# Sharing visits, banks and copies between query and output pieces in a one-core Perceiver layer

## The chip, the cores and the metric

The kernel runs on one core of one Trainium2 chip. The metric is the device time of one launch in microseconds (us). Lower is better.

## The reference, cut to what matters

Sixteen batches of 64 tokens (width 256) attend with 16 heads over 1601 context rows each. Query and output projections work on numbers rounded to eight bits with a scale per row. A retention block and a gated mixture of 16 experts follow. Each block adds to `x`.

```python
q = w8a8_linear(layernorm(x), wq, bq)              # 16 heads of 16
k, v = cond @ wk.T + bk, cond @ wv.T + bv          # cond: (16, 1601, 256)
attn = softmax(q @ k.T / sqrt(16) + mask)          # (16, 16, 64, 1601)
x = x + w8a8_linear(attn @ v, wo, bo)
x = x + retention(layernorm(x))                    # group norm over each head, silu gate, W_O
x = x + experts(layernorm(x))                      # 4 of 16 experts by softmax, one shared
```

## The kernel before, in words

**Tiles and turns.** Tokens form eight tiles of 128 rows, two batches each. A tile has 16 turns (`u`), each for one table of probabilities, 128 rows (two heads by 64 tokens) by 1601 keys. Turns 0 to 7 belong to one batch, 8 to 15 to the next. `n = 16 * i + u` counts turns over the whole attention part, 0 to 127. `ENDS` is 120: from there on (the last batch) no keys or values remain to be projected.

**One turn on TensorE** (`tile` in the tensor block): `turn(i, u, 0)` and `turn(i, u, 1)`, four transposes each of the probabilities into the banks `turned0` and `turned1`; `keys` (6 matmuls) for the next batch; `values` (12 matmuls), which is absent in turns 0 and 8; `turn(i, u, 2)` and `turn(i, u, 3)`, five transposes into the same two banks, once they have been copied out; `scores` for a later turn (12 matmuls, 32 rows each); then, in some turns only, a *visit*: `tokens`, `front_pe` or `query_pe`; then `pv` of the turn before (32 small matmuls).

**The copies.** Group 1 of the transposes is copied out by VectorE (`turned_out`, L931), groups 0, 2 and 3 by ScalarE (L806). In the last batch VectorE has groups 0 and 2, ScalarE 1 and 3. Semaphores `s_ta` and `s_td` count them. ScalarE also takes the exponential of one table in each turn (L797), the high part of the keys, and the copies of values and of `pv`. VectorE also takes the low part of the keys (L273), and adds the mask to the scores with a running minimum (`masked`, L917).

**Query pieces.** The query of tile `i + 1` is made in tile `i`: row norm and rounding on VectorE in parts (`query_dve` 1 in turn 0, 2 in turn 1, 3 in turn 3, 0 of tile `i + 2` in turn 9), a power on GpSimd (`query_pool`), and three TensorE steps (`query_pe`) in turns 2, 3 and 6. The step of turn 3 leaves through VectorE (L434). Before its keys, turn 4 waits for that, since keys use the bank. **Output pieces** of tile `i - 1` (`front_pe`) are made in turns 8, 10 and 14; VectorE's parts of them (`front_dve`) are in turns 4, 5, 11 and 13. All use the bank `bank_v[(u + 1) % 2]`, which `pv` uses two turns later in its rotation.

**The start.** `start()` of each engine splits weights and context into high and low parts, quantizes `wq` and `wo`, makes the query of tile 0, keys and values of batch 0, and the first scores. GpSimd's in-order queue has `query_pool(pool, 1)` ahead of the splits for batch 1.

**Run-out.** Retention is 15 steps in which eight tiles follow each other (`steps(...)`: a number is by how many steps a part is behind). `ret_values` and `head_turned` both write the bank `kv_proj` (`bank_z`), so `ret_values(t)` waits for `ht_affine` of `t - 2`. From step 8 no new tile enters. Then come 25 expert slices, a loop.

## Time and profile before

| | |
|---|---|
| runs, us | 1095.57, 1098.36, 1102.57 (median 1098.36) |
| profiled execution, us | 1107.11, with a span of 1105.3 |
| TensorE / VectorE / ScalarE / GpSimd busy, us | 1045.7 / 697.5 / 632.6 / 395.8 |
| granted TensorE clock, mean share | 0.981 |

The span runs from the first to the last instruction. "Busy" of TensorE counts matmuls in the pipe, not work at its peak, so two turns with the same busy share can differ in length; the starts of the same operation in successive turns measure a turn.

### The profile page before, as it was taken

What the parts mean: (1) busy time and instruction counts of PE and PEld (TensorE: products, weight loads), DVE (VectorE), ACT (ScalarE), POOL (GpSimd) and SP (SyncE); (2) the same over time, 40 slices, a digit from 0 to 9 for tenths busy, and PEclk for the clock granted to TensorE, in tenths of its full rate; (3) what the DMA queues carried; (4) which work ended last, traced back from release to release, by engine and by line L of the source; (5) the groups of instructions that cost most, each with busy time, mean ns of one, the idle gap of its engine ahead of it and who ended that gap; (6) DMA issues with size and microseconds to landing.
All of it is one profiled execution on the core that took longest, in us unless ns stands there. A gap on an engine that the chain in (4) does not pass through costs nothing. (4 is left out here: it accounts for less than half of the span.)

```text
span 1105.3 us, 30512 instructions
## 1 busy us (share of the span) xinstructions
PE 1045.7 (95%) x11938; PEld 911.0 (82%) x11938; DVE 697.5 (63%) x1854; ACT 632.6 (57%) x1235; POOL 395.8 (36%) x424
## 2 busy tenths in 40 slices
PE   3999999999999999999999999998888989999998
PEld 3788988988888898888889889896566778888887
DVE  6666666676666666666666675676467355555555
ACT  2567676776776777777676777766324232232322
POOL 3334325243250533415234251401325534344441
PEclk9999999999999999999999999999899699999999
DMA  7213203031130302303033030202200004333431
GB/s 212 61 31 91 71 22 91 2 96 51 42 95 2 91 25 73 77 17 96 7 86 79 19 91 2 67 2 71 63 1 2 1 4 137 117 112 100 115 118 57
DMA packets 37777, 69.01 MB, mean 62 GB/s; under 512 B 4864, under 2 KB 29184, under 8 KB 37648
## 3 DMA queue, kind: packets, MB, share of 16 engines
q1 hardware_dynamic: 37648, 67.23, 22.2%
q8 instruction: 88, 1.44, 0.5%
q14 instruction: 41, 0.34, 0.1%
HBM read 66.11 MB, written 1.11 MB: 61 GB/s over the span
## 5 line engine op out<-in xcount | busy, mean ns | idle before, releaser
L917 DVE CUSTOM_DVE_ANT_0 probs<-scores,mask 128x384 f32<-128x384 f32 (+1 forms) x384 | 200.6, 572 | 131.7 <-PE attn_out L583 77.4
L604 PE MATMUL turned<-ident_f,probs 128*128 128x128 f32 (+1 forms) x1664 | 233.3, 278 | 16.7 <-ACT probs_t L806 8.9
L797 ACT ACTIVATE probs<-probs,neg_max 128x1601 f32<-128x1601 f32 x128 | 208.4, 1628 | 0.0
L604 PEld LDWEIGHTS turned<-ident_f,probs 128*128 128x128 f32 (+1 forms) x1664 | 182.6, 141 | 31.1 <-ACT probs_t L806 9.6
L806 ACT ACTIVATE probs_t<-turned 128x512 f32<-128x512 f32 x376 | 167.5, 481 | 17.3 <-PE turned L604 17.3
L509 POOL TENSOR_TENSOR out_masked<-out_copied,group 128x512 f32<-128x512 f32 x32 | 33.3, 1040 | 273.3 <-ACT out_copied L813 273.3
L1318 PE MATMUL turned<-x_high,wgu_parts 128*128 128x512 f32 x400 | 128.9, 404 | 0.7 <-POOL x_low L1624 0.6
L209 POOL TENSOR_TENSOR ctx_parts<-ctx_raw,ctx_parts 128x768 fp32r<-128x768 f32 x64 | 115.1, 1799 | 19.8 <-ACT ctx_parts L850 15.0
L931 DVE COPY probs_t<-turned 128x512 f32<-128x512 f32 x136 | 93.8, 690 | 17.5 <-PE turned L604 14.9
L1582 ACT ACTIVATE acts_high<-gated 128x512 fp32r<-128x512 f32 x50 | 31.6, 632 | 112.2 <-DVE gated L1471 102.4
L237 PE MATMUL kv_proj<-ctx_parts,w_kv 128*128 128x384 f32 (+1 forms) x384 | 86.1, 361 | 2.8 <-DVE o_all L434 1.9
L1318 PEld LDWEIGHTS turned<-x_high,wgu_parts 128*128 128x128 f32 x400 | 73.8, 193 | 15.0 <-POOL x_low L1624 0.7
L248 PE MATMUL kv_proj<-w_kv,ctx_parts 128*128 128x256 f32 (+1 forms) x630 | 84.5, 281 | 0.0
L237 PE MATMUL chain<-ctx_parts,w_kv 128*128 128x384 f32 (+1 forms) x360 | 83.1, 366 | 0.1
L248 PEld LDWEIGHTS kv_proj<-w_kv,ctx_parts 128*128 128x128 f32 (+1 forms) x630 | 81.1, 181 | 1.7
L583 PE MATMUL scores<-keys_hi,queries 32*128 32x384 f32 (+1 forms) x768 | 81.1, 392 | 0.3 <-DVE keys_lo L273 0.3
L1318 PE MATMUL turned<-x_low,wgu_parts 128*128 128x512 f32 x200 | 80.3, 401 | 0.0
L583 PE MATMUL attn_out<-keys_hi,queries 32*128 32x384 f32 (+1 forms) x256 | 80.2, 392 | 0.0
L248 PE MATMUL chain<-w_kv,ctx_parts 128*128 128x256 f32 (+1 forms) x582 | 77.1, 282 | 0.0
L203 POOL CAST ctx_parts<-ctx_raw 128x768 fp32r<-128x768 f32 (+1 forms) x60 | 51.4, 857 | 69.5 <-PE kv_proj L248 51.7
L248 PEld LDWEIGHTS chain<-w_kv,ctx_parts 128*128 128x128 f32 (+1 forms) x582 | 75.0, 188 | 0.0
L917 DVE CUSTOM_DVE_ANT_0 probs<-attn_out,mask 128x384 f32<-128x384 f32 (+1 forms) x128 | 73.0, 570 | 0.0
(232 smaller groups left out, 2009.8 us busy)
## 6 DMA issues: line engine op xcount, KB each, us to landing
ctx_raw<-in_ctx_t SPq DMA_DIRECT2D x48, 384.0 KB, 3.3
mask<-in_mask SPq DMA_DIRECT2D x32, 400.2 KB, 6.2
ctx_raw<-in_ctx_t SPq DMA_DIRECT2D x16, 450.0 KB, 3.8
wgu<-in_w_gu SPq DMA_DIRECT2D x25, 256.0 KB, 3.8
combine_rows<-combine_rows SPq DMA_DIRECT2D x20, 256.0 KB, 3.9
wdn<-in_w_dn SPq DMA_DIRECT2D x25, 128.0 KB, 3.8
...
```

Of the source, the lines that this page charges most:

```text
L203: pool.tensor_copy(cx[c][:, 0], raw[c % 2][:, :, 0:CM[c]]).then_inc(s_hi, 1)
L209: pool.tensor_tensor(cx[c][:, 1], raw[c % 2][:, :, 0:CM[c]], cx[c][:, 0].bitcast(F32), ALU.subtract).then_inc(s_split, 1)
L237: mm = pe.matmul(bank[:, 0:CM[c]], w_kv[:, 0, h, a, m * P:(m + 1) * P], cx[c][:, z, a, :], start=(k == 0), stop=(k == 3 * KC - 1))
L248: mm = pe.matmul(bank[0:rows, C * h:C * (h + 1)], cx[c][:, z, a, at:at + rows], w_kv[:, 1, w, a, :], start=(k == 0), stop=(k == 3 * KC - 1))
L509: pool.tensor_tensor(om[:, :, :, :], oc[m][:, :, :, :], group[:, :].unsqueeze(1).unsqueeze(3).to_broadcast([P, 4, 2, N]), ALU.mult).then_i ...
L583: mm = pe.matmul(bank_4[j][:, 0:CM[c]], qb[s][r, m, z].rearrange("p h n -> p (h n)"), keys_part[r, m, cols], start=(k == 0), stop=(k == 2))
L604: mm = pe.transpose(bank_t[g % 2][0:rows, q * P:(q + 1) * P], sm[(u // 4) % 2][u % 4][:, lt * P:lt * P + rows], ident_f[:, :])
L797: act.activation(sm[m][j][:, :], sm[m][j][:, :], ACT.Exp, bias=nmin[:, m, j:j + 1], scale=-1.0, accum_out=sums[s][:, 4 * m + j:4 * m + j + ...
L806: act.activation(pt[u % 2][0:rows, 4 * g:4 * g + k, :], bank_t[g % 2][0:rows, 0:k * P].rearrange("p (t n) -> p t n", t=k), ACT.Copy).then_ ...
L917: dve.tensor_tensor_reduce(out=sm[m][j][:, CO[c]:CO[c] + CH[c]], in0=bank_4[j][:, 0:CH[c]], in1=mk[s][:, CO[c]:CO[c] + CH[c]], scale=-1.0, ...
L931: dve.tensor_copy(pt[u % 2][:, 4 * g:4 * g + 4, :], bank_t[g % 2][:, :].rearrange("p (t n) -> p t n", t=4)).then_inc(s_td, 1)
L1318: mm = pe.matmul(bank[:, :], wgu_p[b][:, w, g, a, :], x3[:, a, cols], start=(k == 0), stop=(k == 3 * KC - 1))
```

## The change

Query pieces are made for tile `i + 2` and share turns 8, 10 and 14 and the bank (from column `C` on) with the output pieces. Their middle step leaves through ScalarE. Tile 0 still has three visits of its own, in turns 2, 4 and 6, for tile 1. VectorE's parts move to turns 1, 5 and 6. In turns 0 and 8 `scores` stands ahead of `turn` 2 and 3. In turns 7 and 15 group 2 is copied by VectorE. In the last batch group 2 has a bank of its own, `scores` stands between groups 2 and 3, and VectorE copies groups 0 and 1. At the start keys and values come ahead of the query. In the run-out three `head_turned` use other banks, and VectorE's `head_normed` comes ahead of `head_sums`.

```diff
 def copies_act(n):
-    return 3 * n - max(n - ENDS, 0)
+    return 3 * n - min(n, ENDS) // PAIRS - max(n - ENDS, 0)
 def copies_dve(n):
-    return n + max(n - ENDS, 0)
+    return n + min(n, ENDS) // PAIRS + max(n - ENDS, 0)
+def turned_bank(n, u, g):
+    return bank_v[(u + 1) % 2] if n >= ENDS and g == 2 else bank_t[g % 2]
...
 # query_act: step 1 is new on ScalarE; query_dve part 3 (VectorE) is gone
+    elif step == 1:
+        act.activation(o_tile(t), bank[:, at:at + C], ACT.Identity, scale=qsc[:, 1:2]).then_inc(s_qtok, 1)
 # query_dve, part 1
     dve.wait_ge(s_qrs, t + 1)
+    after(dve, s_qtok, t)
...
 # gpsimd, tile
-    if h == 3 and i + 2 < TILES:
+    if h == 1 and i + 2 < TILES:
         query_pool(pool, i + 2)
 # gpsimd, after start
-    query_pool(pool, 1)
 for c in range(NC4):
     split(pool, 1, c)
+    if c == 1:
+        query_pool(pool, 1)
...
 # tensor, turn: waits
 if g == 0:
     pe.wait_ge(s_exp, n + 1)
     if n > ENDS:
+        pe.wait_ge(s_td, copies_dve(n) - 1)
+    elif n and u % PAIRS == 0:
         pe.wait_ge(s_td, copies_dve(n))
...
+elif n >= ENDS:
+    if g == 2:
+        pe.wait_ge(s_oc, n - 1)
+    else:
+        pe.wait_ge(s_td, copies_dve(n) + 2)
...
 # tensor, tile: before keys
-if u == 3 and not last:
-    pe.wait_ge(s_qxit, i + 2)
-if u == 4 and not last:
-    pe.wait_ge(s_qtok, i + 2)
-if u == 7 and not last:
-    pe.wait_ge(s_qset, i + 2)
+if u in (3, 9) and (first or u == 9) and i + 2 < TILES:
+    pe.wait_ge(s_qxit, i + 2 + u // PAIRS)
+if u in (5, 11) and (first or u == 11) and i + 2 < TILES:
+    pe.wait_ge(s_qtok, i + 2 + u // PAIRS)
+if u in (7, 15) and (first or u == 15) and i + 2 < TILES:
+    pe.wait_ge(s_qset, i + 2 + u // PAIRS)
...
-turn(i, u, 2)
-turn(i, u, 3)
-if not (last and hh > 3):
-    scores(i, hh, c)
+if n >= ENDS:
+    turn(i, u, 2)
+    if hh < 4:
+        scores(i, hh, c)
+    turn(i, u, 3)
+elif u % PAIRS == 0:
+    scores(i, hh, c)
+    turn(i, u, 2)
+    turn(i, u, 3)
+else:
+    turn(i, u, 2)
+    turn(i, u, 3)
+    scores(i, hh, c)
...
+if first and u in (2, 4, 6):
+    pe.wait_ge(s_vo, VN * (b + 1) + u % PAIRS)
+    query_pe(pe, 1, u // 2 - 1, bank_v[(u + 1) % 2], C)
-if u in (8, 10, 14) and not first:
+if u in (8, 10, 14):
     ...
+    if n >= ENDS:
+        pe.wait_ge(s_ta, copies_act(n) + 1)
+    if i + 2 < TILES:
+        query_pe(pe, i + 2, step, bank_v[(u + 1) % 2], C)
+    if not first:
+        front_pe(pe, i - 1, step, bank_v[(u + 1) % 2])
-if u in (2, 3, 6) and not last:
-    query_pe(pe, i + 1, {2: 0, 3: 1, 6: 2}[u], bank_v[(u + 1) % 2])
...
 # tensor, start: new order up to the first scores
 weights_turned(0), first_keys(0), first_values(0), query 0, first_keys(4), query 1,
 first_keys(1), query 2, first_values(1), first_keys(5), weights_turned(1), ones x diag, scores(0, 0, 0)
...
 # vector, tile
+if n < ENDS and u % PAIRS == PAIRS - 1:      # after keys_low
+    turned_out(i, u, 2)
-if u in (0, 1, 3) and not last:
-    query_dve(dve, i + 1, {0: 1, 1: 2, 3: 3}[u], bank_v[(u + 1) % 2])
-if u == 9 and i + 2 < TILES:
-    query_dve(dve, i + 2, 0)
+if first and u < 2:
+    query_dve(dve, 1, u + 1)
+if u in (1, 5, 6) and i + 2 < TILES:
+    query_dve(dve, i + 2, {1: 0, 5: 1, 6: 2}[u])
...
 # run-out
+bank_h = [bank_z] * 3 + [bank_a[0], bank_a[0], bank_j[1], bank_z, bank_z]    # head_turned, head_out
 # ret_values(t)
-if t >= 2:
+if t >= 2 and bank_h[t - 2] is bank_z:
     need(pe, "ht_affine", t - 2)
...
+need(pe, "ht_affine", t + 4)      # early_up;  t + 5 in early_down
 # decay of the last pair: all four parts in one step
-steps(..., (0, rotate), (0, front), (3, head_sums), (3, centred), (4, head_normed), (5, residual), (5, moments))
+steps(..., (0, rotate), (0, front), (4, head_normed), (3, head_sums), (3, centred), (5, residual), (5, moments))
```

## Rows read from the trace of the kernel before

**Rows 1.** Busy time by stage: window, us, busy per engine (instructions), granted clock, DMA, GB/s.

```profile
140.30:703.40 563.10, 554.23 (x7296) 491.95 (x7297) 376.88 (x1139) 401.56 (x794) 201.94 (x209) 1.00 0.21 55
749.10:783.10 34.00, 27.25 (x454) 21.61 (x454) 20.39 (x52) 21.20 (x43) 4.32 (x6) 1.00 0.20 62
857.10:877.60 20.50, 19.22 (x155) 16.88 (x153) 6.42 (x17) 3.72 (x9) 12.95 (x13) 0.50 0.01 2
```

**Rows 2.** Timeline, TensorE, 20 to 49 us: start, us, what, [idle before, releaser].

```profile
23.49 0.70 PE L745 MATMUL attn_out<-diag,ones 128*128 128x256 f32 x2 [1.90 <-DVE diag L1015]
...
28.22 0.45 PE L583 MATMUL scores<-keys_hi,queries 32*128 32x384 f32 x3
...
48.66 0.66 PE L237 MATMUL kv_proj<-ctx_parts,w_kv 128*128 128x384 f32 x1 [0.98 <-POOL ctx_parts L209]
```

**Rows 3.** Timeline, GpSimd, 44 to 49 us.

```profile
45.02 0.22 POOL L439 TENSOR_SCALAR q_rstd<-q_mean_var 128x1 f32<-128x1 f32 x1 [9.59 <-DVE q_mean_var L419]
```

**Rows 4.** Timeline, TensorE: turns 2 and 5 begin, fifth tile, then last tile.

```profile
432.12 1.09 PE L604 MATMUL turned<-ident_f,probs 128*128 128x128 f32 x8
...
451.79 1.09 PE L604 MATMUL turned<-ident_f,probs 128*128 128x128 f32 x8
...
713.67 1.09 PE L604 MATMUL turned<-ident_f,probs 128*128 128x128 f32 x8
...
732.07 1.09 PE L604 MATMUL turned<-ident_f,probs 128*128 128x128 f32 x8
```

**Rows 5.** Timeline, TensorE, fifth tile: late in turn 6, and turn 8.

```profile
462.56 0.44 PE L393 MATMUL chain<-ident_f,o_all 128*128 128x128 f32 x2
462.92 0.86 PE L632 MATMUL kv_proj<-probs_t,values 128*32 128x128 f32 x24
...
469.29 1.07 PE L604 MATMUL turned<-ident_f,probs 128*128 128x128 f32 x8 [0.35 <-ACT probs_t L806]
...
471.62 0.77 PE L604 MATMUL turned<-ident_f,probs 128*128 128x128 f32 x5 [0.20 <-ACT probs_t L806]
```

**Rows 6.** Waits of TensorE from 47 to 700 us: total us, times, longest.

```profile
PE turned L604 <- ACT probs_t L806: 7.0, 26, 0.3
```

**Rows 7.** Timeline, VectorE, fifth tile: after the mask in turns 0, 5 and 6.

```profile
427.74 0.51 DVE L423 TENSOR_SCALAR o_all<-o_all,q_mean_var,q_rstd 128x256 f32<-128x256 f32 x1
...
429.48 0.69 DVE L931 COPY probs_t<-turned 128x512 f32<-128x512 f32 x1 [0.17 <-DVE q_scales L426]
...
458.96 0.57 DVE L344 TENSOR_SCALAR o_all<-o_all,front_scales 128x256 f32<-128x256 f32 x1
...
460.25 0.68 DVE L931 COPY probs_t<-turned 128x512 f32<-128x512 f32 x1
...
465.27 0.69 DVE L931 COPY probs_t<-turned 128x512 f32<-128x512 f32 x1
```

**Rows 8.** Timeline, TensorE, fifth tile: second transposes of turns 6 and 7.

```profile
461.10 0.71 PE L604 MATMUL turned<-ident_f,probs 128*128 128x128 f32 x5
...
466.65 0.71 PE L604 MATMUL turned<-ident_f,probs 128*128 128x128 f32 x5
```

**Rows 9.** One line's instructions: count, shortest/median/longest ns.

```profile
L423 DVE TENSOR_SCALAR o_all<-o_all,q_mean_var,q_rstd x8: 504/508/1374, 10.2 to 615.4; 128x256 f32<-128x256 f32 x8
```

**Rows 10.** The page, part 5: busy us, mean ns; idle before, releaser.

```profile
L209 POOL TENSOR_TENSOR ctx_parts<-ctx_raw,ctx_parts 128x768 fp32r<-128x768 f32 x64 | 115.1, 1799 | 19.8 <-ACT ctx_parts L850 15.0
```

**Rows 11.** Waits of TensorE from 749.1 to 783.1 us.

```profile
PE turned L604 <- DVE probs_t L931: 5.5, 8, 1.2
PE turned L604 <- ACT probs_t L806: 1.3, 3, 0.5
```

**Rows 12.** Timeline, GpSimd, run-out: one power.

```profile
850.33 2.91 POOL L1612 TENSOR_TENSOR gn_stats<-gn_stats,power 128x16 f32<-128x16 f32 x1
```

**Rows 13.** Timeline, TensorE, run-out.

```profile
863.66 3.60 PE L1265 MATMUL kv_proj<-ret_v,ret_scores 64*64 64x16 f32 x64 [1.28 <-ACT ret_q_blocks L1559]
...
877.79 0.38 PE L1277 MATMUL kv_proj<-ident_f,retained 128*128 128x128 f32 x2
```

More of the change, by code:

```diff
@@ L377, in load_x, with query_pe @@
                 sp.dma_start(xs[:, :], x[bass.ds(t * P, P), :]).then_inc(s_xl, 16)
-            def query_pe(pe, t, step, bank):
+            def query_pe(pe, t, step, bank, at):
                 if step == 0:
@@ L387, in query_pe @@
                     for k in range(KC):
-                        mm = pe.matmul(bank[:, 0:C], qxit[:, k, :], wq_qt[:, k, :], start=(k == 0), stop=(k == KC - 1))
+                        mm = pe.matmul(bank[:, at:at + C], qxit[:, k, :], wq_qt[:, k, :], start=(k == 0), stop=(k == KC - 1))
                 else:
@@ L392, in query_pe, with query_act @@
                     for j in range(KC):
-                        mm = pe.transpose(bank[:, j * P:(j + 1) * P], o_all[:, t, j * P:(j + 1) * P], ident_f[:, :])
+                        mm = pe.transpose(bank[:, at + j * P:at + (j + 1) * P], o_all[:, t, j * P:(j + 1) * P], ident_f[:, :])
                 mm.then_inc(s_qf, 1)
-            def query_act(act, t, step, bank):
+            def query_act(act, t, step, bank, at):
                 act.wait_ge(s_qf, 3 * t + step + 1)
@@ L430, in query_dve @@
                     dve.tensor_scalar(qxi[:, :], o, -ROUND, None, ALU.add).then_inc(s_qi, 1)
-                else:
-                    dve.wait_ge(s_qf, 3 * t + 2)
-                    hold(dve)
-                    dve.tensor_scalar(o, bank[:, 0:C], qsc[:, 1:2], None, ALU.mult).then_inc(s_qtok, 1)
             def query_pool(pool, t):
@@ L601, in turn @@
                         pe.wait_ge(s_td, copies_dve(n) + 1)
+                    bank = turned_bank(n, u, g)
                     for q, lt in enumerate(range(4 * g, min(4 * g + 4, LT))):
                         rows = LAST if lt == LT - 1 else P
-                        mm = pe.transpose(bank_t[g % 2][0:rows, q * P:(q + 1) * P],
+                        mm = pe.transpose(bank[0:rows, q * P:(q + 1) * P],
                                           sm[(u // 4) % 2][u % 4][:, lt * P:lt * P + rows], ident_f[:, :])
@@ L802, in turned_out @@
                     act.wait_ge(s_t, 4 * n + g + 1)
-                    if g == (0 if n < ENDS else 1):
+                    if g == (0 if n < ENDS else 2):
                         after(act, s_pv, n - 1)
@@ L831, in tile @@
                             exp(i, u + 1)
-                        turned_out(i, u, 0 if n < ENDS else 1)
+                        turned_out(i, u, 0 if n < ENDS else 2)
                         if project:
@@ L838, in tile @@
                             values_out(act, 1 - u // PAIRS, u % PAIRS - 1, VN * (b + 1) + u % PAIRS, bank_v[(u + 1) % 2])
-                        if n < ENDS:
+                        if n < ENDS and u % PAIRS < PAIRS - 1:
                             turned_out(i, u, 2)
                         turned_out(i, u, 3)
-                        if u in (8, 10, 14) and not first:
-                            front_act(act, i - 1, {8: 0, 10: 1, 14: 2}[u], bank_v[(u + 1) % 2])
-                        if u in (2, 6) and not last:
-                            query_act(act, i + 1, {2: 0, 6: 2}[u], bank_v[(u + 1) % 2])
+                        if first and u in (2, 4, 6):
+                            query_act(act, 1, u // 2 - 1, bank_v[(u + 1) % 2], C)
+                        if u in (8, 10, 14):
+                            step = {8: 0, 10: 1, 14: 2}[u]
+                            if not first:
+                                front_act(act, i - 1, step, bank_v[(u + 1) % 2])
+                            if i + 2 < TILES:
+                                query_act(act, i + 2, step, bank_v[(u + 1) % 2], C)
                 def start():
@@ L1011, in start @@
                     dve.tensor_scalar(bqd[:, :], bq_s[:, :], float(D) ** -0.5, None, ALU.mult)
-                    query_dve(dve, 0, 3, bank_q)
+                    low(0)
+                    low(4)
                     quantized(1, "wo_loaded")
@@ L1016, in start @@
                                           ALU.mult).then_inc(ev("diag_ready"), 1)
-                    low(0)
-                    low(4)
+                    low(1)
+                    low(5)
                     weights_copied(1, wo_qt)
@@ L1021, in start @@
                     dve.tensor_copy(swo_b[:, :], bank_o[:, 0:C]).then_inc(ev("w_copied"), 1)
-                    low(1)
                     masked(0, 0, 0)
-                    low(5)
                     masked(0, 0, 1)
+                    query_dve(dve, 1, 0)
                     low(2)
@@ L1271, in head_turned @@
             need(pe, "h_ready", t)
-            if t + 1 < TILES:
+            if t == 3:
+                need(pe, "rk_ready", 6)
+            elif t == 5:
+                pe.wait_ge(ev("ret_ready"), 2 * TILES)
+            elif t + 1 < TILES and t != 4:
                 need(pe, "yc_done", t + 1)
@@ L1403, in decay_first @@
         def decay_first(t):
-            pair_decay(t, (0, 2))
+            pair_decay(t, (0, 2) if t < TILES - 1 else (0, 2, 1, 3))
         def decay_rest(t):
-            pair_decay(t, (1, 3))
+            if t < TILES - 1:
+                pair_decay(t, (1, 3))
         def head_sums(t):
@@ L1510, in vector @@
         steps((2, decay_rest), (4, square_sums), (11, early_product), (5, gated), (11, early_low), (1, decay_first), (6, normed),
-              (0, rotate), (0, front), (3, head_sums), (3, centred), (4, head_normed), (5, residual), (5, moments))
+              (0, rotate), (0, front), (4, head_normed), (3, head_sums), (3, centred), (5, residual), (5, moments))
         route()
```

64 lines of the change are left out of this document (33 added, 31 removed).

## The prediction

> **What bounds the kernel now.** I read the page's busy times first and then the busy times by stage [rows 1]: from 140 to 703 us TensorE is busy 554.23 of 563.10 us at a granted clock of 1.00, VectorE 376.88 and ScalarE 401.56; in the last batch TensorE has only 27.25 of 34.00. So the whole span is a TensorE queue, and an edit can gain only what that queue loses: idle time, switches between shapes of matmul, and time at the low clock. Then came the waits of TensorE and its timeline, where the start of the first transposes of each turn measures the turn, since busy time hides a slower pipe. What counts in the answer is how regular it is: what holds in one tile holds in five others.
>
> The profiled execution took 1107.11 us, span 1105.3. I sum against the span and carry the difference to the median of the runs, 1098.36.
>
> **Query pieces, TensorE.** Tile 7 makes no query, so it prices one. Turns 2 to 4 last 451.79 - 432.12 = 19.67 us in the fifth tile and 732.07 - 713.67 = 18.40 in the last [rows 4]: 1.27 us for two visits and the wait of turn 4 for VectorE's part. The visit of turn 6 runs from 462.56 to the start of `pv` at 462.92, 0.36 us [rows 5]. Together 1.63 us a tile, times 7 tiles: 11.4 us. After: in tiles 1 to 5 the query's two matmuls stand directly before the output's two of like shape, with no switch between. I charge 0.55 us a tile for three steps (the visit of 0.36 less its switch, per step about 0.2): 2.8 us. Tile 0 has two sets of visits of its own, for tiles 1 and 2, 1.1 and 0.9 us. 11.4 - 4.8 = **6.6 us gained**. ScalarE's added copies fall between its last probability copy and the copy of `pv`, where it now idles; I find them done 0.3 to 0.6 us before the keys of turns 9, 11 and 15 want the bank. With that cover gone each would cost up to 0.3 us in 5 tiles.
>
> **Turns 7/8 and 15/0.** Without `values` these turns are short, and ScalarE, with two exponentials close together, is late twice: turn 8 begins after 0.35 us idle, its second transposes after 0.20 [rows 5]; in all 7.0 us in 26 waits [rows 6], that is 13 pairs of 0.54. Group 2 on VectorE takes one copy off ScalarE ahead of the first; `scores` covers the second. The idle is counted from a matmul's end, while an unhindered successor starts before it (`pv` at 462.92, the visit's row ends at 463.00), so each wait is 0.1 to 0.3 longer than it shows: I count 0.95 us for a pair. Against it stands the order itself: `scores` between matmuls of full height switches the shape once more, 0.26 us. Net 0.7 us, 14 times, and 0.4 before turn 120: **10.2 us gained**. Bounds: 0.54 less 0.26 is 3.9, 0.95 is 13.7. The Trainium skill (TensorEngine Tiling (Array Packing), Key Properties) speaks against this edit: changing the tiling mode drains TensorE. It gives no price; by it alone each reordered turn would lose.
>
> **VectorE in turns 5 to 7, tiles 1 to 5.** This is what the change moves and pays for. Query part 1 went with turn 0, where nothing else was behind the mask; it lasts from 427.74 to the next copy at 429.48, 1.74 us [rows 7]. Now it stands behind output part 1 in turn 5. There the queue already runs until 460.25, when it copies group 1 of turn 6, 0.68 us [rows 7]. TensorE starts groups 2 and 3 at 461.10, and group 3, which needs that copy, about 0.4 later [rows 8]: slack 0.6 us. The copy would end at 460.25 + 1.74 + 0.68 = 462.67, so group 3 waits 1.1 us. Behind it are `scores`, hence the mask, then query part 2 (as long as output part 1, 460.25 - 458.96 = 1.29) and the copy of turn 7. That now ends at 465.27 + 0.69 for a group 3 at about 467.1 [rows 7, 8], slack 1.1; 1.29 and the 0.36 of the visit that is gone overdraw it by 0.5. Turn 7's added copy of 0.69 us then fits under `scores`. 1.6 us, 5 tiles: **8.0 us lost**. In tile 0 output part 1 is absent, in tiles 6 and 7 the query. Bounds: nothing if slack is larger than I read, 2.4 a tile if the parts run long.
>
> **Last batch.** TensorE waits 5.5 us for VectorE and 1.3 for ScalarE there [rows 11]. With a third bank and `scores` after group 2, no wait remains for VectorE in turns 120 to 122, only up to 0.4 for the second copy. In turns 123 to 127 group 3 follows two copies (1.38 us) that begin behind group 0, and has 0.94 us of transposes before it: about 0.5 us each. Total left near 2.8, plus three switches of 0.2: 6.8 - 3.4 = **3.4 us gained**; bounds 2 and 5. The weights of the next stage load behind turn 119 and are hidden either way.
>
> **Start.** The first scores start at 28.22 [rows 2], 4.7 us after the product with `diag` at 23.49, with keys 1 and values 1 between. Now these run while the query is made. But `wo` is still quantized by the same VectorE queue, 0.4 later, `diag` after it, and then come two low parts of 0.6 and two copies of 0.4: I put the first scores at 26.0, 2.2 earlier. One more keys (1.2 us) is out of the way behind, and as TensorE now idles before, I let about 1.6 go to the low clock: **1.8 us gained**, bounds 0 and 3.5. Turn 0: TensorE waits 0.98 us for context [rows 2], since GpSimd stood 9.59 us before `query_pool(1)` with the splits behind it [rows 3], and the matmul after it lasts 0.66, at the low clock. Now the splits go first. The gain of 2.5 shrinks to 1.9 because query part 1 delays the copy of turn 1: **1.9 us gained**, bounds 1 and 3.5.
>
> **Run-out.** `ret_values(7)` waits 1.28 us for `head_out(5)` [rows 13]; with another bank it doesn't. But `head_normed` first puts `head_sums` behind a power of 2.91 us [rows 12], so what each step frees in one queue it binds in the other; following both queues I find `head_turned(6)`, now at 877.79 [rows 13], 1.4 us earlier: **1.5 us gained**, bounds -1 and, if the clock stays high, 7.
>
> **Sum.** 6.6 + 10.2 - 8.0 + 3.4 + 1.8 + 1.9 + 1.5 = 17.4 us. 1105.3 - 17.4 = 1087.9 span, and 1098.4 - 17.4 = **1081 us** as median.
>
> **Rivals.**
> 1. *VectorE's parts stay hidden* (its queue gets ahead because turn 4's wait is gone, or parts are shorter): the 8.0 come back, 1073. For it: VectorE is busy two thirds of the stage. Against: the copy's start follows the mask, and the mask follows `scores` of the same turn, so it can't run ahead. Chance 0.15.
> 2. *GpSimd blocks VectorE's moved parts.* L423 took 504 ns at best and 1374 once, beside a GpSimd subtraction [rows 9]; GpSimd's L209 lasts 1.8 us [rows 10] and in turns 5 to 7 runs for the next batch. One such block a tile costs 1.5 more in 5 tiles: 1088. Chance 0.2. The Trainium skill (SBUF — State Buffer, Who interferes with whom) states such a lock on the shared port for copies and tensor_scalar; the trace bears it in one L423 of eight.
> 3. *The other side: slower.* The same mechanism, all of it: three of the added VectorE operations in turns 5 and 6 each wait out a subtraction, 5.4 us a tile, 27 in five, against 17.4: 1108. It decides from 3.5 us a tile. One in eight of L423 is long, so 0.03.
> 4. *The run-out stays at the low clock.* It has 0.50 from 857.1 to 877.6 [rows 1]. If it lasts 16 us longer, to where the expert slices begin, and half of that is work, it costs 8 us: 1089. Or it never falls: 6 gained, 1075. Chance 0.1 and 0.05.
> 5. *The edits at turns 0 and 8 do nothing*, since ScalarE's lateness moves one wait on: 10.2 less, 1091. Against: its copy of group 0 ends 0.3 us before `scores` end. Chance 0.07.
>
> The forecast has 0.4. **Range**: the forecast's own bounds give 1075 to 1087; with rivals 1, 2 and 4 it is 1071 to 1092, which leaves out 0.2. About 1% (11 us) is what a measurement can tell from no change. Faster by over 1% means below 1087.4: the forecast, rival 1, the high clock and about half of rival 2 and of the rest, 0.74; within 1% 0.23; slower 0.03.
>
> **What the profile after would show.** Turns 2 to 4 of a middle tile 18.4 us long. No wait for ScalarE's L806 at turns 0 and 8. In tiles 1 to 5 a wait for VectorE's copy in turn 6 of about 1.1 us and in turn 7 of 0.5, none in tile 6: that settles rivals 1 to 3. A last batch near 30.5 us. First scores near 26, turn 0 without a wait for context. If turn 6 shows no wait I misread the slack; if turn 8 is as long as now, the switch ate the gain.

## The result, and the profile after

The changed kernel takes **1093.20 us** (median of 6 runs, 1091.47 to 1095.89), the kernel before 1100.47 in the runs beside it (1095.57 to 1104.85). The ratio is 0.9927, 95% interval 0.9898 to 0.9957: 7.3 us faster, not 17.4, and outside the range of 1071 to 1092 us. The profiled execution of the changed kernel took 1095.89 us with a span of 1094.1.

Where the time went is read from TensorE's timeline. The start of the first transposes of each turn cuts the span into pieces; the pieces below are worked out from those starts and add up to the span. Each kernel has a second trace from the experiments. Tiles are numbered from 0 (the "fifth tile" is tile 4, the "sixth" tile 5). "Tiles 1 to 5" have both a query and an output to make, tile 0 has no output, tiles 6 and 7 have no query.

| us | before | before, again | after | after, again | gain (means) | predicted |
|---|---|---|---|---|---|---|
| start, to turn 0 | 46.61 | 45.44 | 44.65 | 46.31 | 0.5 | 1.8 |
| tile 0 | 93.70 | 92.06 | 90.58 | 90.64 | 2.3 | 2.9 |
| tiles 1 to 5 | 469.25 | 469.37 | 470.68 | 469.81 | **-0.9** | **4.4** |
| tile 6 | 93.86 | 93.91 | 91.50 | 91.46 | 2.4 | 3.0 |
| tile 7, turns 0 to 7 | 45.71 | 45.71 | 45.44 | 45.41 | 0.3 | 0.4 |
| last batch | 33.97 | 33.99 | 30.32 | 30.28 | 3.7 | 3.4 |
| retention and run-out | 110.55 | 108.29 | 109.07 | 106.90 | 1.4 | 1.5 |
| experts | 211.67 | 212.03 | 211.87 | 211.85 | 0.0 | 0 |
| span | 1105.3 | 1100.8 | 1094.1 | 1092.7 | 9.7 | 17.4 |

Busy time by stage of the changed kernel (window, us, busy per engine, granted clock, DMA share, GB/s), for tiles 1 to 5, tile 6 and the last batch:

```profile
135.20:605.90 470.70, 461.45 (x6092) 412.73 (x6081) 317.35 (x956) 330.99 (x655) 168.87 (x176) 1.00 0.22 56
605.90:697.40 91.50, 91.01 (x1220) 81.67 (x1211) 60.77 (x183) 64.90 (x127) 33.00 (x34) 1.00 0.21 53
742.80:773.20 30.40, 26.51 (x467) 21.87 (x455) 20.48 (x54) 20.77 (x42) 4.33 (x6) 1.00 0.24 69
```

In tile 6 TensorE is busy 91.01 of 91.50 us. In tiles 1 to 5 it is idle for 9.25 us, where in the six tiles of [rows 1] it was idle for 8.9: the idle time has moved and not gone. TensorE's waits from 135.2 to 605.9 us say where to (total, times, longest), first after, then the same tiles before:

```profile
PE turned L616 <- DVE probs_t L965: 7.4, 9, 1.7
PE kv_proj L644 <- DVE keys_lo L277: 1.4, 5, 0.3
```

```profile
PE turned L604 <- ACT probs_t L806: 5.7, 21, 0.3
```

The waits for ScalarE's copy [rows 6] are gone, as forecast; 7.4 us of waits for VectorE's copy stand in their place, and a wait that the prediction did not have: `pv` (L644) for the low part of the keys (L277).

The turns of single tiles, in us (a turn lasts from its first transposes to the next turn's):

| turn | 0 | 1 | 2 | 3 | 4 | 5 | 6 | 7 | 8 | 9 | 10 | 11 | 12 | 13 | 14 | 15 |
|---|---|---|---|---|---|---|---|---|---|---|---|---|---|---|---|---|
| before, fifth tile | 4.61 | 5.64 | 5.93 | 6.34 | 7.41 | 5.91 | 6.08 | 5.51 | 4.82 | 5.64 | 6.06 | 5.81 | 6.90 | 5.69 | 6.08 | 5.47 |
| after, fifth tile | 4.71 | 5.65 | 5.72 | 5.81 | 6.91 | 5.83 | **6.96** | 5.48 | 4.71 | 5.64 | 6.29 | 5.82 | 6.89 | 5.70 | 6.31 | 5.09 |
| after, tile 6 | 4.71 | 5.65 | 5.73 | 5.81 | 6.91 | 5.91 | 5.71 | 5.10 | 4.72 | 5.64 | 6.06 | 5.81 | 6.90 | 5.69 | 6.08 | 5.08 |

Turns 2 to 4 take 18.44 us (18.40 forecast). Turns 10 and 14, which now carry the query, cost 0.23 each; turn 8 carries it for nothing. Turn 6 is what the query pays: 6.96 in the fifth tile, 7.59 in tile 1 and 7.99 in tile 2. Two single turns are also longer than their like and were not explained: turn 7 of tile 3 (5.82 for 5.48) and turn 13 of tile 5 (6.05 for 5.70), in both traces of this kernel. For each of them one VectorE instruction starts 0.35 us later than its like in other tiles, and no wait explains it.

Timeline of TensorE, fifth tile, second transposes of turns 6 and 7 (start, us, what, idle before and releaser):

```profile
456.54 0.60 PE L616 MATMUL turned<-ident_f,probs 128*128 128x128 f32 x4
458.16 0.32 PE L616 MATMUL turned<-ident_f,probs 128*65 128x128 f32 x1 [1.02 <-DVE probs_t L965]
...
462.96 0.60 PE L616 MATMUL turned<-ident_f,probs 128*128 128x128 f32 x4
463.74 0.33 PE L616 MATMUL turned<-ident_f,probs 128*65 128x128 f32 x1 [0.18 <-DVE probs_t L965]
```

Timeline of VectorE, the same stretch: query part 1 (L431 to L434) stands behind output part 1 (L348 to L350), and the copy that TensorE waits for stands behind both:

```profile
454.40 0.67 DVE L348 TENSOR_SCALAR o_all<-o_all,front_scales 128x256 f32<-128x256 f32 x1
455.17 0.29 DVE L349 TENSOR_SCALAR o_all<-o_all 128x256 f32<-128x256 f32 x1
455.57 0.29 DVE L350 TENSOR_SCALAR o_int<-o_all 128x256 bf16<-128x256 f32 x1
455.78 0.41 DVE L431 TENSOR_SCALAR o_all<-o_all,q_mean_var,q_rstd 128x256 f32<-128x256 f32 x1
...
457.42 0.69 DVE L965 COPY probs_t<-turned 128x512 f32<-128x512 f32 x1 [0.17 <-DVE q_scales L434]
```

Part 1 takes 457.42 - 455.78 = 1.64 us (1.74 was reckoned), the copy ends at 458.11, and group 3 starts there. So much is the forecast. The next lines are tile 2: TensorE, VectorE and GpSimd.

```profile
267.39 0.60 PE L616 MATMUL turned<-ident_f,probs 128*128 128x128 f32 x4
269.59 0.32 PE L616 MATMUL turned<-ident_f,probs 128*65 128x128 f32 x1 [1.60 <-DVE probs_t L965]
```

```profile
266.61 1.01 DVE L431 TENSOR_SCALAR o_all<-o_all,q_mean_var,q_rstd 128x256 f32<-128x256 f32 x1
267.73 0.42 DVE L432 TENSOR_REDUCE q_scales<-o_all 128x1 f32<-128x256 f32 x1
```

```profile
266.64 0.83 POOL L207 CAST ctx_parts<-ctx_raw 128x768 fp32r<-128x768 f32 x1 [0.91 <-DMA ctx_raw<-in_ctx_t]
267.55 1.68 POOL L213 TENSOR_TENSOR ctx_parts<-ctx_raw,ctx_parts 128x768 fp32r<-128x768 f32 x1
```

L431 takes 1.01 us instead of 0.41 and ends at 267.62, 0.15 after the cast's end at 267.47; the reduction behind it has its usual 0.42 although GpSimd's subtraction runs beside it. Below, such a hold of L431 by a GpSimd operation is called a *meeting*. TensorE's idle grows to 1.60 us, and from 271.0 to 274.4 us the granted clock is 0.50:

```profile
271.00:274.40 3.40, 3.40 (x38) 3.29 (x31) 3.05 (x12) 0.87 (x2) 0.00 (x0) 0.50 0.83 184
```

Against tile 1, which has a meeting of the same length and no fall, turns 6 and 7 are 1.15 us longer (14.21 for 13.06). This fall did not come again in any of the other eleven traces of kernels with the changed attention.

### The profile page after: what moved, and what is told of

It reads as the page before. It is cut to its first block and busy times, and to the rows that moved or that the text cites. A ratio compares the mean times of both kernels' runs of the same rounds, so it can differ in the third digit from the quotient of the medians.

```text
span 1094.1 us, 30518 instructions
## 1 busy us (share of the span) xinstructions
PE 1041.0 (95%) x11938; PEld 910.9 (83%) x11938; DVE 701.9 (64%) x1861; ACT 627.3 (57%) x1228; POOL 395.4 (36%) x424
## 5 line engine op out<-in xcount | busy, mean ns | idle before, releaser
L616 PEld LDWEIGHTS turned<-ident_f,probs 128*128 128x128 f32 (+1 forms) x1632 | 179.8, 141 | 27.0 <-DVE probs_t L965 15.3
L835 ACT ACTIVATE probs_t<-turned 128x512 f32<-128x512 f32 (+1 forms) x353 | 156.1, 474 | 21.4 <-PE turned L616 20.7
L213 POOL TENSOR_TENSOR ctx_parts<-ctx_raw,ctx_parts 128x768 fp32r<-128x768 f32 x64 | 115.4, 1803 | 19.2 <-ACT ctx_parts L883 14.4
L513 POOL TENSOR_TENSOR out_masked<-out_copied,group 128x512 f32<-128x512 f32 x32 | 33.3, 1041 | 237.9 <-ACT out_copied L842 237.9
L965 DVE COPY probs_t<-turned 128x512 f32<-128x512 f32 x151 | 103.2, 688 | 13.1 <-PE turned L616 10.7
```

Source lines behind the costliest of these rows:

```text
L213: pool.tensor_tensor(cx[c][:, 1], raw[c % 2][:, :, 0:CM[c]], cx[c][:, 0].bitcast(F32), ALU.subtract).then_inc(s_split, 1)
L616: mm = pe.transpose(bank[0:rows, q * P:(q + 1) * P], sm[(u // 4) % 2][u % 4][:, lt * P:lt * P + rows], ident_f[:, :])
L835: act.activation(pt[u % 2][0:rows, 4 * g:4 * g + k, :], turned_bank(n, u, g)[0:rows, 0:k * P].rearrange("p (t n) -> p t n", t=k), ACT.Copy ...
L965: dve.tensor_copy(pt[u % 2][:, 4 * g:4 * g + 4, :], bank_t[g % 2][:, :].rearrange("p (t n) -> p t n", t=4)).then_inc(s_td, 1)
```

## The experiments

The variants change the kernel after, and are named by what they do. Turns and stages in us, from the trace of each; a median stands where a variant ran several times, the others ran once:

| kernel | turn 0 | turn 6 | turn 7 | turn 8 | turn 15 | tiles 1 to 5 | span | median, ratio to before |
|---|---|---|---|---|---|---|---|---|
| after, again | 4.71 | 6.92 to 7.54 | 5.49 | 4.71 | 5.09 | 469.81 | 1092.7 | 1092.74, 0.9927 |
| part 1 in turn 2 | 4.71 | 5.71 | 5.49 | 4.71 | 5.09 | 463.79 | 1085.4 | 1086.91, 0.9866 |
| parts in turns 2, 3 | 4.71 | 5.71 | 5.09 | 4.71 | 5.09 | 461.19 | 1082.0 | 1085.90, 0.9862 |
| cast held back | 4.71 | 6.91 to 6.94 | 5.48 | 4.70 | 5.09 | 467.79 | 1092.2 | |
| group 0 on VectorE | 4.49 | 6.94 to 7.44 | 5.48 | 4.59 | 5.10 | 467.73 | 1089.5 | |
| old order | 4.85 | 6.91 to 7.45 | 5.49 | 5.18 | 5.09 | 472.45 | 1095.3 | |
| group 2 on ScalarE | 4.47 | 6.92 to 7.47 | 5.50 | 4.69 | 5.50 | 470.13 | 1092.0 | |
| parts in turns 0, 1 | 4.71 | 5.71 | 5.09 | 4.71 | 5.09 | 459.69 | 1082.6 | |
| both repairs | 4.50 | 5.71 | 5.09 | 4.59 | 5.09 | 458.15 | 1076.2 | 1080.88, 0.9823 |

### The changed kernel once more

> The changed kernel itself, once more: the reference for its variants, and a second trace of the long turns. In its first trace turn 6 lasts 6.96 us in tiles 3 to 5, 7.59 in tile 1 and 7.99 in tile 2, where one query operation of VectorE (L431) lasts 1.04 and 1.01 us instead of 0.41, beside a GpSimd cast that starts 0.07 and 0.04 us behind it. If the meeting is fixed by the program's order, tiles 1 and 2 show it again, with turn 6 at 7.6 and up. If it hangs on when a piece of context arrives by DMA, it falls on other tiles, on more or on none: then a tile without it has 6.96 us in turn 6, one with it 7.6, and the whole mid-attention of five tiles varies between 467.6 (no meeting: 5 x 93.52) and some 472 us. Ratio to the kernel before 0.993 either way.

Median 1092.74 us, ratio 0.9927 (0.9899 to 0.9954). Turn 6 was long in tiles 1, 2 and 3 (7.54, 7.46, 7.47), where L431 took 1.01, 0.92 and 0.94, and 6.92 in tiles 4 and 5, where it took 0.41. So the meeting is not fixed by the program's order. Over the seven traces that keep the two parts in turns 5 and 6 with the cast left free, 18 of 35 turns 6 are over 7.2 us; in 17 of them L431 is held (0.64 to 1.04 us). In the eighteenth it is not: there 0.46 us of idle stands before L434 where 0.10 is usual. That is again a delay of 0.35 us, as for turn 7 of tile 3 and turn 13 of tile 5; its cause was not found.

### Query part 1 in turn 2

```diff
-if u in (1, 5, 6) and i + 2 < TILES:
-    query_dve(dve, i + 2, {1: 0, 5: 1, 6: 2}[u])
+at = {1: 0, 5: 1, 6: 2} if first else {1: 0, 2: 1, 6: 2}
+if u in at and i + 2 < TILES:
+    query_dve(dve, i + 2, at[u])
```

> The changed kernel with query part 1 in turn 2 instead of 5 (tiles 1 to 5). Theory A (VectorE's queue is overfull from turn 5 on): the wait for VectorE's copy in turn 6 is gone, so turn 6 falls from 6.96 to 5.7 us as in tile 6, which has no query; turn 7 from 5.48 to 5.1 or up to 5.3 if part 2 alone still costs; turns 2 and 3 stay 5.73 and 5.81. A middle tile takes 91.9 to 92.3 us instead of 93.5 to 95.2, and the kernel is 7 to 10 us faster than the changed one. Rival B (the wait comes from something else in turns 5 to 7, such as GpSimd's context work or output part 1 alone): turn 6 stays near 7. Rival C (the load is only moved): turn 3 or 4 gets the 1.2 us, the tile stays at 93.5.

Turn 6 fell to 5.71 us in four of the five tiles, and L431 to 0.41 in all. Five tiles took 463.79 us, 6.0 less than the second trace of the changed kernel; the median is 1086.91 (1085.72 to 1087.76; ratio 0.9866, 0.9809 to 0.9924). Theory A holds and B falls. A part of C is true: turn 3 grew from 5.81 to 6.11, because part 1 is ahead of its copy. Turn 7 stayed at 5.49: that wait belongs to part 2, which is still in turn 6.

### Both parts early, in turns 2 and 3

The same edit with `{1: 0, 2: 1, 3: 2}`.

> The changed kernel with query part 1 in turn 2 and part 2 in turn 3 (tiles 1 to 5). Theory A, with both parts as loads of their own: turn 6 at 5.7 and turn 7 at 5.1 us as in tile 6, turns 2 to 4 at 5.73, 5.81, 6.91; a middle tile 91.9 us, 0.0 to 0.4 less than with part 1 alone moved. If turn 4, in which the mask's last step also reduces the maxima, has no slack on VectorE, it grows by up to 0.5 and the tile is no better than with part 1 alone.

Turn 7 fell to 5.09 as well. The turn that I feared for, turn 4, stayed at 6.91; turn 3 has 6.12. Five tiles took 461.19 us, the median is 1085.90 (ratio 0.9862, 0.9804 to 0.9920). So the two parts in turns 5 and 6 cost 8.6 us in five tiles. With the meetings taken out (next run) it is 6.6, or 1.32 a tile net of the 0.3 in turn 3, hence 1.6 a tile in turns 6 and 7.

### GpSimd's cast held back

```diff
 for c in range(NC4):
+    if h == 1 and c == 2 and i + 2 < TILES:
+        pool.wait_ge(s_qd, 7 * (i + 2) + 5)
     split(pool, b + 2, c)
```

> The changed kernel, but GpSimd starts its third cast of context in turns 4 to 7 only when VectorE has finished query part 1 (a wait on the part's semaphore), so that the two never meet. Theory A1 (VectorE's SBUF operations are held by a GpSimd operation that runs, and end 0.15 us after it): L431 lasts 0.41 in each of tiles 1 to 5, turn 6 is 6.96 in all five (7.6 nowhere), no wait of TensorE exceeds 1.1 us there and the clock doesn't fall in mid-attention; five tiles take 5 x 93.5 = 468 us. Rival: if the 1.0 us of L431 has another cause, it stays in some tile although no cast is near. The wait in turn 6 of 1.0 us itself stays under both.

VectorE, then GpSimd, tile 2:

```profile
266.19 0.41 DVE L431 TENSOR_SCALAR o_all<-o_all,q_mean_var,q_rstd 128x256 f32<-128x256 f32 x1
```

```profile
267.81 0.82 POOL L207 CAST ctx_parts<-ctx_raw 128x768 fp32r<-128x768 f32 x1 [2.49 <-DVE q_scales L434]
```

L431 took 0.41 in all five tiles, turn 6 between 6.91 and 6.94, and the clock stayed high. Five tiles took 467.79 us. That is the change without meetings: 1.5 us less than before, where the prediction had 4.4. The first trace of the changed kernel has 2.9 us more: two meetings of 0.65, the fall of the clock with 1.15, and some tenths over all tiles. In the other traces a meeting costs about 0.55.

### Group 0 of turns 0 and 8 copied by VectorE

```diff
-turned_out(i, u, 0 if n < ENDS else 2)          # ScalarE
+if n >= ENDS: turned_out(i, u, 2)
+elif u % PAIRS: turned_out(i, u, 0)
-if n < ENDS:                                    # VectorE
+if n < ENDS and u % PAIRS:
     turned_out(i, u, 1)
 else:
     turned_out(i, u, 0)
     turned_out(i, u, 1)
```

(and the counts `copies_act` and `copies_dve` and TensorE's waits for groups 2 and 3, which follow from it).

> The changed kernel, but in turns 0 and 8 VectorE, not ScalarE, also copies group 0, so that ScalarE goes from the exponential straight to the high part of the keys. Theory D (with scores moved ahead, pv of turns 0 waits for the low part of that turn's keys, behind exponential, group 0's copy, high part and low part: 0.3 us each, which ate the gain of the new order): the waits of pv for L277 (2.3 us, 9 times) vanish, turn 0 falls from 4.71 to 4.50, turn 8 to 4.5 or 4.6 only where it has one visit or none (tiles 0 and 6) and stays 4.71 in tiles 1 to 5, where two visits fill the time. In all 1.5 to 2 us less between turns 0 and 120. Rival E (what is left in these turns is the switch between shapes of matmul, 0.26 us each): no change, 4.71 everywhere.

First the changed kernel, turn 0 of the sixth tile: ScalarE, VectorE, TensorE.

```profile
513.95 0.59 ACT L835 ACTIVATE probs_t<-turned 128x512 f32<-128x512 f32 x1
514.42 0.58 ACT L260 ACTIVATE keys_hi<-kv_proj,bks 128x384 fp32r<-128x384 f32 x1
```

```profile
515.11 0.62 DVE L277 SCALAR_TENSOR_TENSOR keys_lo<-kv_proj,bks,keys_hi 128x384 fp32r<-128x384 f32 x1 [1.17 <-ACT keys_hi L260]
```

```profile
514.83 0.77 PE L616 MATMUL turned<-ident_f,probs 128*128 128x128 f32 x5
515.87 0.86 PE L644 MATMUL kv_proj<-probs_t,values 128*32 128x128 f32 x24 [0.28 <-DVE keys_lo L277]
```

The last transposes end some 0.3 us before `pv` starts: it writes the bank that the keys lie in, and their low part is late by the copy of group 0. In the variant, the same turn, ScalarE and TensorE:

```profile
512.73 0.19 ACT L829 ACTIVATION_READ_ACCUMULATOR probs<-probs,neg_max 128x1 f32 x1
513.09 0.58 ACT L260 ACTIVATE keys_hi<-kv_proj,bks 128x384 fp32r<-128x384 f32 x1 [0.16 <-PE kv_proj L241]
```

```profile
513.70 0.76 PE L619 MATMUL turned<-ident_f,probs 128*128 128x128 f32 x5
514.53 0.86 PE L647 MATMUL kv_proj<-probs_t,values 128*32 128x128 f32 x24
```

The high part now starts as soon as the keys are there, `pv` waits for nothing, turn 0 takes 4.49 us. No wait for L277 is left anywhere. Theory D holds to 0.01 us in turn 0; turn 8 with two visits gained 0.12 where nothing was expected. From turn 0 to turn 120 it is 3.0 us less than in the second trace of the changed kernel, more than the 1.5 to 2 expected.

### The old order in turns 0 and 8

```diff
-elif u % PAIRS == 0:
-    scores(i, hh, c)
-    turn(i, u, 2)
-    turn(i, u, 3)
```

> The changed kernel with the old order in turns 0 and 8 (both group 2 and 3 before scores); group 2 of turn 7 stays on VectorE. My prediction priced the order at about +0.25 us a turn (a wait of some 0.5 gone, a switch of 0.26 added). The account of the two traces says: group 2 can start only when ScalarE has copied group 0, 2.5 us behind the turn's start, and pv follows 1.42 us later, so turn 0 becomes 4.86 instead of 4.71 and turn 8 with two visits 5.1 to 5.2; 3.5 to 4.5 us more up to turn 120. If the new order gains nothing because its switch and its wait for the low keys cost as much, turn 0 stays 4.6 to 4.7 and turn 8 at 4.7 to 4.9.

TensorE's waits from 136 to 609 us:

```profile
PE turned L616 <- ACT probs_t L831: 4.2, 10, 0.4
```

Turn 0 takes 4.85, turn 8 5.18 us: the order is worth 0.14 and 0.47. In all tiles 1 to 5 lose 2.6 us against the second trace of the changed kernel, and the loss from turn 0 to turn 120 is 3.4 us.

### Group 2 of turns 7 and 15 back on ScalarE

```diff
-return 3 * n - min(n, ENDS) // PAIRS - max(n - ENDS, 0)
+return 3 * n - max(n - ENDS, 0)
-if n < ENDS and u % PAIRS < PAIRS - 1:
+if n < ENDS:
     turned_out(i, u, 2)
```

(VectorE's copy of group 2 and TensorE's wait for it in turns 0 and 8 go.)

> The changed kernel with group 2 of turns 7 and 15 back on ScalarE; scores stay ahead in turns 0 and 8. If this copy is what made ScalarE late at the next turn's start, its wait returns: turn 15 goes from 5.09 to 5.5 in every tile, turn 7 from 5.09 to 5.5 in tile 6; turns 0 and 8 stay 4.71 or reach 4.8, since everything on ScalarE is later. Then this half of the edit is worth 0.40 us for each of 15 turns, 6 us in all, and the order the rest. In turn 7 of tiles 1 to 5 nothing is gained by it as long as VectorE is late there: 5.5 with either, since VectorE's own wait covers it.

TensorE's waits from 136 to 606 us:

```profile
PE turned L614 <- DVE probs_t L963: 7.9, 10, 1.5
PE turned L614 <- ACT probs_t L833: 2.0, 6, 0.3
```

Turn 15 takes 5.50, as expected. But turn 0 fell to 4.47, not rose to 4.8: TensorE begins it 0.4 us later, and nothing then waits for the low keys. So the pair 15/0 takes 9.97 us with the order alone, 9.94 with group 2 on VectorE alone (5.09 + 4.85), 9.80 with both and 10.09 before. Alone they give 0.12 and 0.15, together 0.29: about one wait each, where I had counted 0.7. Only with group 0 on VectorE too do they reach 9.59, a gain of 0.5.

### Both parts in turns 0 and 1

```diff
-if u in (1, 5, 6) and i + 2 < TILES:
-    query_dve(dve, i + 2, {1: 0, 5: 1, 6: 2}[u])
+if first and u in (1, 5, 6):
+    query_dve(dve, 2, {1: 0, 5: 1, 6: 2}[u])
+at = {0: 1, 1: 2, 9: 0}
+if u in at and (u == 9 or not first) and i + 2 + u // 9 < TILES:
+    query_dve(dve, i + 2 + u // 9, at[u])
```

(GpSimd's root of the query moves to the last quarter of the tile before.)

> The changed kernel with query part 1 and 2 in turns 0 and 1 of the tile, as before the change, part 0 in turn 9 of the tile before, and GpSimd's root with it (tile 0 keeps turns 5 and 6). In turns 2 and 3 the parts cost 0.3 us in turn 3 (6.12 instead of 5.81). If that is part 1's 1.7 us ahead of the copies of a full turn, turns 0 and 1, with nothing else on VectorE, take them for nothing: 4.71, 5.64, 5.73, 5.81 as in tile 6, a middle tile 91.9 us, 1.5 us less over five tiles than with turns 2 and 3. Rival: turn 0 is short and VectorE late in it, so turn 1 grows by 0.3 and nothing is gained.

VectorE in turn 0 of the fifth tile, and the GpSimd operation beside it:

```profile
417.58 0.94 DVE L431 TENSOR_SCALAR o_all<-o_all,q_mean_var,q_rstd 128x256 f32<-128x256 f32 x1
```

```profile
417.33 1.04 POOL L513 TENSOR_TENSOR out_masked<-out_copied,group 128x512 f32<-128x512 f32 x1 [1.38 <-ACT out_copied L844]
```

L431 is held in every tile here (0.94 to 0.95, ending 0.15 after L513), and it costs nothing: turns 0 to 3 are 4.71, 5.64, 5.73 and 5.81, and a middle tile is 91.87 us. The same delay that costs 0.55 in turn 5 is free in turn 0, since nothing but the mask stands before it. Five tiles take 459.69 us, the 1.5 less than with turns 2 and 3 that were expected.

### Both repairs in one kernel

The edits of the last run and of "group 0" together.

> Both repairs in one kernel: query parts 1 and 2 in turns 0 and 1 of tiles 1 to 5 (part 0 in turn 9 of the tile before), and group 0 of turns 0 and 8 copied by VectorE. If the two don't touch, turn 0 takes 4.49 and turn 8 4.59 us, turn 1 5.64, turn 6 5.71, turn 7 5.09: a middle tile 91.5 us, five of them 458, against 459.7 with the parts alone and 467.7 with group 0 alone. Rival: in turn 0 VectorE now copies two groups, and with part 1 behind its mask the copy for turn 1 is late, so turn 1 grows by 0.2 to 0.5 and the sum is no better than with the parts alone. Time: 1082 us, 0.984 of the kernel before, 0.990 of the changed one; with the rival 1084.

Tiles 1 to 5, busy time by stage:

```profile
135.60:593.70 458.10, 457.59 (x6085) 410.76 (x6080) 324.14 (x964) 326.20 (x645) 168.25 (x174) 1.00 0.22 57
```

TensorE is busy 457.59 of 458.10 us, and no wait of it for VectorE or ScalarE is left in this stage: the two repairs don't disturb each other. The median is **1080.88 us** (1078.01 to 1084.22), ratio 0.9823 (0.9785 to 0.9862): the 1081 us that were forecast for the change are reached with two of its placements corrected. That the figure is the same is chance, since the terms behind it are others.

### The kernel before, once more

> The kernel before itself, for a second trace: its first trace spans 1105.3 us and its runs vary from 1095.6 to 1107.0, the changed kernel's only from 1091.1 to 1095.9. Tiles 1 to 6 should again take 93.8 us each within 0.1. If the spread comes from where the clock falls, this trace differs from the first in the stretches around the low windows alone (start, turn 0, run-out), and has fewer or shorter ones if its span is shorter: the run-out 106.5 to 111 us, tile 0 93.7, or 92.5 to 93 without the low window in turn 0. The median gain of the change (7 us) is then less than the 11.2 us between the first two traces because that trace of before had an unusually slow run-out.

TensorE in turn 0, to be held against [rows 2]:

```profile
47.49 1.29 PE L237 MATMUL kv_proj<-ctx_parts,w_kv 128*128 128x384 f32 x6 [0.98 <-POOL ctx_parts L209]
```

The wait is the same 0.98 us, but the clock is not low here, and the six products take 1.29 us where the first trace had 2.26. Turns 0 and 1 together take 10.82 us instead of 12.46 (after: 9.82). Tiles 1 to 6 agree with the first trace within 0.1 us each. So 1.6 us of the gain in tile 0 were a low stretch of one execution. Between these two traces the kernel before differs in start, turn 0 and run-out, and hardly in the mid-attention.

### The run-out: banks alone, and none of it

```diff
-(0, rotate), (0, front), (4, head_normed), (3, head_sums), (3, centred), ...
+(0, rotate), (0, front), (3, head_sums), (3, centred), (4, head_normed), ...
```

> The changed kernel with the run-out's third bank and the joined decay, but VectorE's head_normed behind head_sums and centred again, as before the change. My prediction: the two orders free in one queue what they bind in the other, and with the bank alone the 1.28 us wait of the value products for the copied heads goes, but head_normed comes later by one reduction and the centring (about 0.9 us), on the chain that sets the run-out. Expected 0 to 1.5 us longer than with both. Compare the length of the long low window (17.1 us in all traces of the changed kernel, 20.5 before): if it is 20.5 here, the order made the difference, else the banks.

> The changed kernel with the whole run-out as before the change: one bank for the turned heads, decay in two parts, head_normed last. My prediction priced the change here at 1.5 us, from the wait of 1.28 that goes. The traces show 110.6 us before and 109.1 after where the low windows ahead of the run-out are alike (6.8 and 3.4 us), and 106.9 to 105.4 where they are shorter. If 1.5 us is right, this kernel takes 107 to 110.6 us there, 1.5 above a run of the changed kernel with the same low windows, and its long low window is 20.5 us again instead of 17.1. If the change in the run-out does nothing and the difference was low windows alone, it takes 105.5 to 109 like the others and has a long low window of 17.1.

The second has that edit, and in addition one bank for all turned heads, the decay in two parts, and no waits in the early expert work. TensorE's waits from 770 us on, value products (L1301) and turned heads (L1317, in the old run-out L1313): the changed kernel, banks alone, old run-out.

```profile
PE scores L1317 <- DVE retained L1467: 1.6, 1, 1.6
PE kv_proj L1301 <- DVE ret_scores L1441: 0.8, 2, 0.5
PE kv_proj L1301 <- DVE retained L1458: 0.6, 2, 0.4
PE turned L1317 <- DVE retained L1467: 0.6, 1, 0.6
```

```profile
PE scores L1317 <- DVE retained L1467: 1.7, 1, 1.7
PE turned L1317 <- DVE retained L1467: 0.9, 1, 0.9
PE kv_proj L1301 <- DVE ret_scores L1441: 0.8, 2, 0.5
```

```profile
PE kv_proj L1301 <- DVE ret_scores L1435: 2.5, 3, 1.8
PE kv_proj L1301 <- ACT ret_q_blocks L1595: 1.6, 2, 1.3
PE kv_proj L1313 <- DVE retained L1460: 1.1, 1, 1.1
```

The wait of 1.3 us for the copied heads is gone, but one of 1.6 for the heads to be turned has come. Together these waits are 3.6, 3.4 and 5.2 us.

How long the clock was low in this stage; for the changed kernel's long stretch the busy time by stage has this row, to be held against the last of [rows 1]:

```profile
847.80:864.90 17.10, 15.24 (x111) 13.01 (x109) 7.37 (x18) 3.02 (x8) 11.82 (x13) 0.50 0.00 1
```

| | stage, us | low clock ahead of the run-out, us | in the run-out, us |
|---|---|---|---|
| before, first and second trace | 110.55, 108.29 | 10.2, 3.4 | 20.5, 23.9 |
| old run-out | 106.38 | 0 | 20.5 |
| after, first and second trace | 109.07, 106.90 | 10.2, 6.8 | 17.1, 17.1 |
| parts in turns 2, 3 | 105.90 | 3.4 | 17.1 |
| banks alone | 103.38 | 0 | 17.1 |
| both repairs | 105.57 | 0 | 20.5 |

With no low stretch ahead, banks alone takes 3.0 us less than the old run-out. It was expected to be 0 to 1.5 us longer than with VectorE's new order and is shorter than every trace that has it, so that order gains nothing that shows. The stage follows the sum of its low stretches: 17.1 us gives 103.4, 20.5 gives 105.6 to 106.4, 27.3 gives 108.3 to 109.1.

The other traces decide more. Half of the low time is about what half speed costs (1.6 us for 3.4 in turns 0 and 1 above). Take it off, and the stage lasts 94.6 to 96.1 us in all 14 traces: 95.3 on average in the ten that have the whole change, 94.9 with the banks alone, and 95.3 in the three with the old run-out. So no gain from the waits as such shows; the three range over 1.5 us, which leaves room for some half a microsecond. What shows is less time at the low clock. The long stretch is 17.1 us in ten of the eleven traces with the changed banks and 20.5 in the eleventh ("both repairs"), and 20.5, 20.5 and 23.9 with the old run-out. The stretches ahead of it come to 0 to 10.2 us in both forms and vary from one execution to the next. Why the long one is shorter was not tested.

## Why the prediction was wrong

**Query visits: right.** Turns 2 to 4 gained 1.23 us and the visit in turn 6 0.37; turns 10 and 14 pay 0.23 each. Net 1.15 a tile; 1.08 was reckoned for tiles 1 to 5.

**Turns 7/8 and 15/0: the step that failed first.** I priced the waits of a pair at 0.95, took 0.26 off for the switch and had 0.7 for each of 14 pairs. A pair 15/0 gave 0.29, a pair 7/8 in tile 6 0.5; in tiles 1 to 5 the 0.4 of turn 7 is covered by VectorE's own lateness. Even with that 0.4 counted here, the edit gave 5.7 us instead of 10.2. The working followed the copy of group 0 and stopped there. It did not follow what stands behind this copy on ScalarE, the high part of the keys, nor who waits for that through VectorE: `pv`. The group-0 variant shows that this chain took 0.22 of each turn 0, and the two variants that undo one half each show that a half is worth 0.12 to 0.15 in such a pair. Rival 5 (nothing at all) was wrong too: the old order costs 3.4 us.

The rest of the miss is the price of the waits. The first, in turn 15, was worth 0.39 (5.48 to 5.09). For the second, before the change the transposes of group 2 start 0.54 us behind the start of the last key product in all 13 such turns from 100 us on, where the value products, which wait for nothing, start 0.17 behind it: 0.37. That makes 0.76 and not 0.95; I had added 0.1 to 0.3 to each wait that a row shows, and the measured ones exceed their rows (0.35 and 0.20) by 0.04 and 0.17. The order costs about what I took: 4.61 less 0.37 would be 4.24, and turn 0 takes 4.49 when nothing waits in it, 0.25 more. So the 0.29 measured are 0.76 of waits, less 0.25 for the order and 0.22 for the new chain.

The Trainium skill (TensorEngine Tiling (Array Packing), Key Properties) says that a change of tiling mode drains TensorE. The traces agree that a switch costs: from the start of the last key product 0.27 us pass to the first of `scores`, against 0.17 to the value products, which are of like height. From the last of `scores` back to the transposes it is 0.26. The order still won, since the wait that it hides is longer.

**VectorE's queue: the mechanism and its size were right, its regularity was not.** The wait of turn 6 was 1.0 us as the row shows it (1.25 in the length of the turn; 1.1 predicted), of turn 7 0.4 (0.5), none in tile 6. Rival 1 fell. Rival 2 came true at a third of its price: 0.55 us a meeting instead of 1.5, in half of the tiles instead of all, 1.3 to 2.0 us in five tiles, and once the clock fell behind it for 1.15 more. My price went by the subtraction of 1.8 us [rows 10]; what counts is the piece of the GpSimd operation that is left when VectorE comes, here a cast of 0.83.

I also misread [rows 9]. I said that one L423 of eight was held. All eight were. Six of them took 0.50 to 0.51 us and ended 0.15 us after GpSimd's L509, as in the fifth tile ([rows 7] has L423 at 427.74), one took 0.69 and one 1.37. With no GpSimd operation beside it the same line takes 0.41. GpSimd in the first trace, then VectorE in the second trace of the kernel before:

```profile
427.06 1.04 POOL L509 TENSOR_TENSOR out_masked<-out_copied,group 128x512 f32<-128x512 f32 x1 [1.69 <-ACT out_copied L813]
```

```profile
9.01 0.41 DVE L423 TENSOR_SCALAR o_all<-o_all,q_mean_var,q_rstd 128x256 f32<-128x256 f32 x1
```

So a chance of one in eight, on which the chance of rival 3 rested, was no measure of how often they meet.

**Start and turn 0: a term sized on one execution.** The first scores start at 25.38 us (26.0 predicted; 28.22 before):

```profile
25.38 0.69 PE L587 MATMUL scores<-keys_hi,queries 32*128 32x384 f32 x3 [1.01 <-DVE swo_b L1058]
```

In the second traces they start at 26.55 and 27.00. Turn 0 begins at 44.6 to 46.3 us in twelve traces of kernels with this start, 45.3 on average, against 46.6 and 45.4 before: 0.7 of the 1.8. Two things go with the rest. The clock was low for 3.4 us in both starts before and in seven of the twelve after (45.0 on average), but for 6.8 in the other five (45.8). And before, this stretch was over when `scores` began (24.3 to 27.7 us), while after it reaches past their start (25.2 to 28.6, and 24.0 to 30.8 in the second trace): from the first scores to turn 0 pass 19.3 and 19.8 us instead of 18.4. The 1.9 for turn 0 contained a low stretch of the clock that the second trace of before does not have; 1.0 is what the edit gives.

**Last batch: right. Run-out: right in size, by luck.** The last batch gave 3.7 for 3.4; the waits for VectorE there are 3.3 us in 6, and 2.8 us were forecast. The run-out's 1.4 for 1.5 did not come as told, since a wait of 1.6 replaced the one of 1.28. It came by less time at the low clock, and with that taken off the stages before and after are equal on average.

**Sum.** Between the 17.4 forecast and the 9.7 of the traces lie 7.7 us: 4.5 in the pairs (0.7 of it in tile 0), about 2.5 for meetings and the fall of the clock, 1.3 at the start, and 0.6 the other way for visits, last batch and rounding. The traces leave 9.7, the medians 7.3: the base of the prediction was the profiled execution of before, and both of its traces (1107.1 and 1102.6 us) lie above its median of 1100.5.
